# Waits carried by the instructions themselves, and passed waits left out, in a three-stage transformer block

**Profiler page.** How to read it: one execution, slowest core, us unless ns; L and a number is a source line. 1 busy time by engine, 2 the same in 40 slices (tenths; PEclk the granted TensorE clock), 3 DMA queues, 4 the chain that set the end, 5 groups by cost and what they waited for, 6 DMA issues and landing times.

```text
span 146.4 us, 2901 instructions; the slowest of 8 cores (143.5 to 146.4 us)
## 1 busy us (share of the span) xinstructions
PE 118.6 (81%) x542; PEld 88.7 (61%) x542; DVE 108.4 (74%) x373; ACT 86.4 (59%) x225; POOL 76.4 (52%) x101
## 2 busy tenths in 40 slices
PE   5759839999696879998959598965996798979744
PEld 2258627886484448876728474843764686568443
DVE  0268997699799989978574696953895299998941
ACT  4033544787776444424959635399568987678420
POOL 3236872464189991579354446650222167867900
PEclk9999985799999999999999999999999999999968
DMA  4999970000000000000000000000000000000011
GB/s 84 197 302 323 318 265 1 2 4 0 0 4 0 0 0 0 7 2 0 0 0 0 4 0 0 0 2 0 4 2 0 2 0 2 0 4 4 0 36 36
DMA packets 2321, 5.89 MB, mean 40 GB/s; under 512 B 256, under 2 KB 1024, under 8 KB 2304
## 3 DMA queue, kind: packets, MB, share of 16 engines
q1 hardware_dynamic: 2304, 5.71, 13.5%
HBM read 5.45 MB, written 0.26 MB: 39 GB/s over the span
## 4 chain that ended last, share of the span: by engine, by line
PE 40%; issue 21%; DVE 17%; ACT 12%; DMA 5%; POOL 2%; DVEq 1%; SPq 1%; ACTq 0%; POOLq 0%
PE h L778 10%; PE h L779 8%; PE h L780 8%; DMA w_raw<-w 5%; ACT gate L752 5%; DVE gated L1121 3%; DVE w_l L953 2%; ACT L752 2%; PE bank_S L888 2%; PE bank_S L818 1%; DVE gated L1115 1%; ACT L745 1%; ACT w_raw L745 1%; DVE g_sum L1151 1%; DVE chosen L1058 1%
## 5 line engine op out<-in xcount | busy, mean ns | idle before, releaser
L778 PE MATMUL h<-w_h,xT_h 128*128 128x512 f32 x96 | 43.3, 451 | 6.4 <-DVE gated L1121 2.9
L752 ACT ACTIVATE gate<-h 128x256 f32<-128x256 f32 x96 | 35.4, 382 | 17.6 <-PE h L780 17.0
L615 POOL TENSOR_TENSOR gated<-gated 128x512 f32<-128x512 f32 x27 | 34.6, 1284 | 12.8 <-ACT gated L724 6.1
L779 PE MATMUL h<-w_l,xT_h 128*128 128x512 f32 x96 | 39.1, 407 | 0.0
L780 PE MATMUL h<-w_h,xT_l 128*128 128x512 f32 x96 | 38.9, 405 | 0.0
L1121 DVE SCALAR_TENSOR_TENSOR gated<-h,comb,gate 128x256 f32<-128x256 f32 x56 | 25.4, 471 | 6.2 <-ACT gate L752 5.9
L778 PEld LDWEIGHTS h<-w_h,xT_h 128*128 128x128 f32 x96 | 19.0, 198 | 12.5 <-issue 9.8
L780 PEld LDWEIGHTS h<-w_h,xT_l 128*128 128x128 f32 x96 | 18.8, 196 | 4.6
L779 PEld LDWEIGHTS h<-w_l,xT_h 128*128 128x128 f32 x96 | 18.9, 197 | 2.2
L1115 DVE TENSOR_TENSOR gated<-h,gate 128x256 f32<-128x256 f32 x40 | 16.1, 415 | 4.6 <-ACT gate L752 4.6
L724 ACT ACTIVATE gated<-gated,comb 128x256 f32<-128x256 f32 x34 | 16.5, 504 | 3.8 <-DVE comb_sum L1105 3.6
(11 more groups left out here) (200 smaller groups left out, 221.0 us busy)
## 6 DMA issues: line engine op xcount, KB each, us to landing
w_raw<-w SPq DMA_DIRECT2D x8, 512.0 KB, 10.2
params_rows<-params SPq DMA_DIRECT2D x1, 641.0 KB, 15.2
ident_x<-x SPq DMA_DIRECT2D x1, 256.0 KB, 13.6
out<-ident_x SPq DMA_DIRECT2D x4, 64.0 KB, 1.6
ident_x<-x SPq DMA_DIRECT2D x1, 200.0 KB, 2.8
ident_x<-x SPq DMA_DIRECT2D x1, 128.0 KB, 9.8
```

Source lines behind the costliest of these rows:

```text
L615: ins = pool.tensor_tensor(g[:, 0:2, :], g[:, 0:2, :], g[:, e:e + 2, :], ALU.add)
L752: act.activation(gate[:, b % RING, :], h_bank[b % RING][:, H:2 * H], ACT.Sigmoid).then_inc(gate_done, 1)
L778: pe.matmul(dst, a_h, b_h, start=True, stop=False)
L779: pe.matmul(dst, a_h, b_l, start=False, stop=False)
```

**Timings so far.**

| | us |
|---|---|
| time, median of 3 runs | 148.53 (147.91 to 148.8) |
| profiled execution, span of the slowest core (core 4) | 146.4 |
| spans of the 8 cores | 143.5 to 146.4 |
| PE busy, 542 matmuls | 118.6 (81%) |
| DVE busy, 373 instructions | 108.4 (74%) |
| ACT busy, 225 instructions | 86.4 (59%) |
| POOL busy, 101 instructions | 76.4 (52%) |
| instructions in all, waits and branches among them | 2901 |
| chain that ended last, by engine | PE 40%, issue 21%, DVE 17%, ACT 12%, DMA 5% |

**Computes.**

```python
def ffn(x):                                    # E = 8 experts, H = 256, the best 2 of 8 count
    scores = softmax(x @ Wg.T)
    val, idx = top_k(scores, 2)
    val = val / (val.sum(-1) + 1e-9)
    comb = (one_hot(idx, E) * val[..., None]).sum(-2)
    for e in range(E):
        a, b = split(x @ W1[e].T + b1[e], 2)
        out += ((a * sigmoid(b)) @ Wo.T + bo) * comb[..., e:e + 1]
    return out

x = x + 0.5 * ffn(layernorm(x))
x = x + attention(layernorm(x))                # causal; layer norm of (out + v), then Wfc and bfc
x = x + 0.5 * ffn(layernorm(x))
```

**Patch.** Waits ride on the instructions.

A helper remembers, for each engine, the highest value of each semaphore that the engine has waited for, and leaves a wait out where that value covers it. Of the waits that are left, one is put on the instruction that needs it; where there are several, the others stay separate instructions ahead of it. The order of the waits of one instruction changes with this in some places. All engines but the DMA queue's own do so. No arithmetic, no tile and no place in the order of work is changed.

```diff
+class Waits:
+    def __init__(self, eng):
+        self.eng, self.passed = eng, {}
+    def due(self, sem, value):
+        if self.passed.get(sem.name, 0) >= value:
+            return False
+        self.passed[sem.name] = value
+        return True
+    def wait_ge(self, sem, value):
+        if self.due(sem, value):
+            self.eng.wait_ge(sem, value)
+    def _wait_ge(self, ins, sem, value):
+        if self.due(sem, value):
+            ins._wait_ge(sem, value)
+        return ins
...
             def gates(b):
-                act.wait_ge(h_done, b + 1)
-                act.activation(gate[:, b % RING, :], h_bank[b % RING][:, H:2 * H], ACT.Sigmoid).then_inc(gate_done, 1)
+                wait._wait_ge(act.activation(gate[:, b % RING, :], h_bank[b % RING][:, H:2 * H], ACT.Sigmoid),
+                        h_done, b + 1).then_inc(gate_done, 1)
...
             def exps(j, c):
-                act.wait_ge(max_done, j + 1)
-                act.activation(probs[:, j, 4 * c * P:4 * c * P + w], bank[BANK["sc", j, c]][:, 0:w], ACT.Exp,
-                               bias=neg_max[:, j:j + 1],
-                               accum_out=row_sum[:, j, c:c + 1]).then_inc(read_out[BANK["sc", j, c]], 1)
+                wait._wait_ge(act.activation(probs[:, j, 4 * c * P:4 * c * P + w], bank[BANK["sc", j, c]][:, 0:w], ACT.Exp,
+                                       bias=neg_max[:, j:j + 1], accum_out=row_sum[:, j, c:c + 1]),
+                        max_done, j + 1).then_inc(read_out[BANK["sc", j, c]], 1)
...
             def experts(b):
                 r, e = BEATS[b]
-                if b >= RING:
-                    pe.wait_ge(gated_done, b - RING + 1)
-                if r == 0:
-                    pe.wait_ge(*((low_pool, LOW_POOL.index(e) + 1) if e in LOW_POOL else (low_dve, LOW_DVE.index(e) + 1)))
-                if r in FIRST_ROWS and e == 0:
-                    unit_read(pe, "xT", norm_of_row(r))
-                product(h_bank[b % RING][:, :], xT_h[:, r, :], xT_l[:, r, :], w1_h[:, e, :], w1_l[:, e, :])\
-                    .then_inc(h_done, 1)
+                to = h_bank[b % RING][:, :]
+                if r in FIRST_ROWS and e == 0:
+                    wait.wait_ge(*free("xT", norm_of_row(r)))
+                if r == 0:
+                    wait.wait_ge(*((low_pool, LOW_POOL.index(e) + 1) if e in LOW_POOL else (low_dve, LOW_DVE.index(e) + 1)))
+                ins = pe.matmul(to, xT_h[:, r, :], w1_h[:, e, :], start=True, stop=False)
+                if b >= RING:
+                    wait._wait_ge(ins, gated_done, b - RING + 1)
+                pe.matmul(to, xT_h[:, r, :], w1_l[:, e, :], start=False, stop=False)
+                pe.matmul(to, xT_l[:, r, :], w1_h[:, e, :], start=False, stop=True).then_inc(h_done, 1)
...
             def weigh_5(g):
                 lo, hi = FFN_GROUPS[g]
-                chain.after("z_den", g)
-                chain.step(dve.reciprocal(z_inv[:, lo:hi], z_den[:, lo:hi]), "z_inv", g)
+                chain.step(wait._wait_ge(dve.reciprocal(z_inv[:, lo:hi], z_den[:, lo:hi]), *chain.of("z_den", g)), "z_inv", g)
...
             def gate_products(b):
...
-                dve.wait_ge(gate_done, b + 1)
-                dve.scalar_tensor_tensor(out=gated[:, r % G_RING, e, :], in0=h_bank[b % RING][:, 0:H],
-                                         scalar=comb[:, r, e:e + 1], in1=gate[:, b % RING, :],
-                                         op0=ALU.mult, op1=ALU.mult).then_inc(gated_done, 1)
+                wait._wait_ge(dve.scalar_tensor_tensor(out=gated[:, r % G_RING, e, :], in0=h_bank[b % RING][:, 0:H],
+                                                 scalar=comb[:, r, e:e + 1], in1=gate[:, b % RING, :],
+                                                 op0=ALU.mult, op1=ALU.mult), gate_done, b + 1).then_inc(gated_done, 1)
```

More of the change, by code:

```diff
@@ L374, in step, with of @@
         self.count[name] = self.n
-    def after(self, *name):
-        self.eng.wait_ge(self.sem, self.count[name])
+    def of(self, *name):
+        return self.sem, self.count[name]
 def stages_of(line):
@@ L559, in _, with rstd @@
         def _(pool):
[L560 to L566, removed]
+            wait, chain = Waits(pool), Chain(pool_chain)
+            def rstd(mv, var, result, lo, hi, stat, n, done):
+                add = pool.tensor_tensor(var[:, lo:hi], mv[:, lo:hi, 1], ln_eps[:, 0:hi - lo], ALU.add)
+                chain.step(wait._wait_ge(add, stat, n), "var")
+                power = pool.tensor_tensor(result[:, lo:hi], var[:, lo:hi], minus_half[:, 0:hi - lo], ALU.pow)
+                wait._wait_ge(power, *chain.of("var")).then_inc(done, 1)
@@ L596, in sums @@
                 g = gated[:, 0:MACRO].rearrange("p t e h -> p t (e h)")
                 scaled = [n + 1 for n, (r, e2) in enumerate(RAW_BEATS) if r < MACRO and e2 < e + 2]
+                if e > 2:
+                    wait.wait_ge(*chain.of("sums", e - 2))
                 if scaled:
[L600 to L604, removed]
+                    wait.wait_ge(scaled_done, max(scaled))
@@ L606, in tile_sums @@
+                ins = pool.tensor_tensor(g[:, :, 0:2 * H], g[:, :, 0:2 * H], g[:, :, e * H:(e + 2) * H], ALU.add)
+                chain.step(wait._wait_ge(ins, gated_done, beat_of(MACRO - 1, e + 1) + 1), "sums", e)
             def tile_sums(r, e):
                 g = gated[:, r % G_RING]
-                pool.wait_ge(gated_done, beat_of(r, e + 1) + 1)
+                if e > 2:
+                    wait.wait_ge(*chain.of("tile_sums", r, e - 2))
                 if RAW_E[r] and (e == 2 or RAW_E[r] > e):
-                    pool.wait_ge(scaled_done, RAW_BEATS.index((r, min(RAW_E[r], e + 2) - 1)) + 1)
@@ L613, in tile_sums @@
-                if e > 2:
-                    chain.after("tile_sums", r, e - 2)
+                    wait.wait_ge(scaled_done, RAW_BEATS.index((r, min(RAW_E[r], e + 2) - 1)) + 1)
                 ins = pool.tensor_tensor(g[:, 0:2, :], g[:, 0:2, :], g[:, e:e + 2, :], ALU.add)
+                wait._wait_ge(ins, gated_done, beat_of(r, e + 1) + 1)
                 if e == E - 2 and r in TOTAL_DVE:
@@ L718, in scaled @@
                 act.activation(beta_rows[:, :], ident, ACT.Identity, bias=cols[:, 1:2], scale=0.0).then_inc(sq_scaled, 1)
             def weigh_raw(r, e):
[L722 to L725, removed]
+                wait.wait_ge(gated_done, beat_of(r, e) + 1)
@@ L727, in sigmoids @@
+                wait._wait_ge(act.activation(gated[:, r % G_RING, e, :], gated[:, r % G_RING, e, :], ACT.Copy,
+                                       scale=comb[:, r, e:e + 1]), comb_done, group_of_row(r) + 1).then_inc(scaled_done, 1)
             def sigmoids(g):
                 lo, hi = FFN_GROUPS[g]
-                act.wait_ge(below_done, g + 1)
-                act.activation(sig_pos[:, lo:hi, :], below_max[:, lo:hi, :], ACT.Sigmoid)
+                wait._wait_ge(act.activation(sig_pos[:, lo:hi, :], below_max[:, lo:hi, :], ACT.Sigmoid), below_done, g + 1)
@@ L766, in _ @@
         def _(pe):
+            wait = Waits(pe)
             def begin(*unit):
                 if USE[unit]:
-                    pe.wait_ge(read_out[BANK[unit]], USE[unit])
+                    wait.wait_ge(read_out[BANK[unit]], USE[unit])
                 return bank[BANK[unit]]
@@ L774, in end @@
                 ins.then_inc(written[BANK[unit]], 1)
[L776 to L780, removed]
             def xT(g):
                 lo, hi = NORM_GROUPS[g]
-                pe.wait_ge(f_xn, g + 1)
                 to = begin("xT", g)
                 for r in range(lo, hi):
-                    last = pe.transpose(to[:, (r - lo) * P:(r - lo + 1) * P], xn[:, r, :], ident)
+                    last = wait._wait_ge(pe.transpose(to[:, (r - lo) * P:(r - lo + 1) * P], xn[:, r, :], ident), f_xn, g + 1)
                 end(last, "xT", g)
@@ L792, in router @@
                 lo, hi = FFN_GROUPS[g]
-                for n in sorted({norm_of_row(r) for r in range(lo, hi)}):
-                    unit_read(pe, "xT", n)
-                pe.wait_ge(wg_ready, 1)
+                wait.wait_ge(wg_ready, 1)
                 to = begin("lg", g)
@@ L799, in router @@
                     at = (r - lo) * 2 * E
-                    pe.matmul(to[:, at:at + 2 * E], xT_h[:, r, :], wg_hl[:, :], start=True, stop=False)
+                    wait._wait_ge(pe.matmul(to[:, at:at + 2 * E], xT_h[:, r, :], wg_hl[:, :], start=True, stop=False),
+                            *free("xT", norm_of_row(r)))
                     last = pe.matmul(to[:, at:at + E], xT_l[:, r, :], wg_hl[:, 0:E], start=False, stop=True)
@@ L848, in qv_of @@
                     if t % 2 == 0:
-                        pe.matmul(to[:, at:at + P], wqk[:, :], aT_rows[:, t, :], start=True, stop=True)
+                        wait._wait_ge(pe.matmul(to[:, at:at + P], wqk[:, :], aT_rows[:, t, :], start=True, stop=True),
+                                *free("aT", a))
                         at += P
```

(140 more changed lines are left out.)

252 lines of the change are left out of this document (114 added, 138 removed).

**Effect.** New time over old: 0.9594, so faster.

| | before | after |
|---|---|---|
| time, median | 148.67 us (147.91 to 149.36) | 142.46 us (141.94 to 143.63) |
| ratio to before, 95% interval | | 0.9594 [0.9542, 0.9646] |
| profiled execution, slowest core | 146.4 us (core 4) | 140.8 us (core 2) |
| instructions of that core | 2901 | 2047 |
| separate wait instructions of a core on PE, DVE, ACT, POOL | 304, 379, 247, 130 | 80, 46, 43, 37 |

The change saves 4.1%, 6.0 us by the ratio (0.0406 x 148.67). The engines execute the same number of instructions; the granted clock is no better (0.951 to 0.976 by core, against 0.953 to 1.000). Every ratio here is formed from fast executions alone, with the kernel before run again beside them; two of those later executions, at 150.83 and 151.80 us, are left out because the cores of one die had a granted clock of 0.80 to 0.84 in them.

What follows compares the result with a forecast made beforehand. No single engine was taken to bound the kernel; only issue time on the TensorE, ScalarE and VectorE chain could shrink. 2 us for handoffs and 0.7 us for table loads: 148.5 - 2.7 = 145.8 us, range 142.8 to 148.8 us.

Steps and rivals of the forecast that it cites:

- 0.01 to 0.03 us of each handoff: At every handoff between engines, the step from released wait to next instruction goes; 2 to 5 us if all on the chain.
- about 180 handoffs: On the chain that ended last, 31 us of issue time at some 0.17 us per handoff.
- The table load: Ahead of exp, the load could run during the wait for the maximum; up to 1.3 us go, 0.7 us counted.
- Passed waits are free: On TensorE, leaving out already passed waits gains nothing: matmuls start 0.24 us apart across one, against 0.23 us within a beat.
- The loop of TensorE, ScalarE and VectorE: The chain that ended last passes round these three engines, with 21% of it, 31 us of 146.4, issue time.
- The other side, a worse rhythm: VectorE or ScalarE order their shared loop worse; some ten 0.2 us losses give 150.5 us; slower by over 1%: chance 0.09.

**Why the time fell by more than twice what was predicted.**

**The main cause.** An instruction that carries the wait that releases it starts 33 to 55 ns after its producer's end on VectorE, ScalarE and TensorE; with a separate wait ahead of it, it started 97 to 146 ns after. On GpSimd it is 78 against 143 ns. The kernel fell from 148.67 to 142.46 us (ratio 0.9594 [0.9542, 0.9646]), and with the waits carried but none left out it still came to 0.9642, while with waits left out but none carried it stood at 0.9986 [0.9957, 1.0015]. The sum, from variants that carried more and more waits: leaving out 0.1%; the wait of attention's exp 1.2% (1.8 us); the three waits of each beat 0.5% (0.7 us); all other waits 2.2% (3.3 us).

**The step that failed: "0.01 to 0.03 us of each handoff".** The prediction reasoned that most of a handoff is the producer's write and the signal, and that only the step from the released wait to the next instruction goes. The mechanism was right, and its size was three times too small or more: 60 to 91 ns go, 60 of ScalarE's 97 ns and 91 of the 146 ahead of a matmul. The prediction said that no row shows this, but the trace of before does record the wait instructions, here TensorE's and VectorE's of the beats on core 4 (length in ns, smallest/median/largest):

```profile
L908 PEldq EVENT_SEMAPHORE  x92: 51/51/51, 15.7 to 134.5; - x92
L1120 DVEq EVENT_SEMAPHORE  x56: 21/21/21, 33.8 to 131.0; - x56
```

The wait before a weight load began 40 ns after its producer's end and ran for 51 ns, and the load began 25 ns after it; on VectorE the wait began 37 ns after the producer's end, ran for 21 ns, and the instruction began 45 ns later (medians of the 8 cores). What follows the 40 and 37 ns, 76 and 66 ns, is about what goes (63 and 69 ns).

**The count, "about 180 handoffs", was too high.** It divided all 31 us of issue time on the chain by 0.17 us. But 17.7 us of them are 31 stretches of over 0.26 us each, while a handoff with one wait took 0.10 to 0.15 us. One of the two rows that the price was read from was no handoff either: in the 0.24 us of issue ahead of a sigmoid (`gate`), ScalarE was working on something else, as the timeline of that place shows (core 4):

```profile
52.45 0.38 ACT L680 ACTIVATE gT_rows<-bank_T 128x256 f32<-128x256 f32 x1 [0.53 <-PE bank_T L809]
52.73 0.38 ACT L752 ACTIVATE gate<-h 128x256 f32<-128x256 f32 x1
```

Where ScalarE did stand at this handoff, it took 97 ns. Without the 1.3 to 1.9 us of the table load, 4.1 to 4.7 us of the 6.0 remain for the handoffs, which are 60 to 70 handoffs of 65 to 70 ns (an estimate from the two). So two errors went in opposite directions: a price of 0.02 us where some 0.07 was right, and a count of 180. The prediction cut their product, 3.6 us, to 2 for what would not stay on the chain; measured are the 4.1 to 4.7 us. With the table load this put the result at 145.8 us, with 142.8 as the lower bound; 142.46 came out, 0.3 us below it.

**The table load was foreseen, and held back too much.** Five loads of exp's table had 1.3 us of idle time ahead of them, ended by the maximum that exp needs; the prediction counted 0.7 us of it. It was one load, the one ahead of the exp of attention's third tile, and all of its 1.28 us went: putting only the exp's wait back cost 1.3% (ratio 0.9725 against 0.9594), and carrying only the exp's gained 1.2%. The load is a ScalarE instruction with no wait of its own, placed directly ahead of the exp: a separate wait stands before both (the load began 0.08 us behind the maximum), and a carried one between them (the load began 1.4 us ahead of it). The Trainium skill, "ScalarE: Activation LUTs", section "What ACT_TABLE_LOAD costs", gives about 1283 ns for the load, which the trace agrees with (1283 ns), and a drain of about 1380 ns after it. The drain is not seen here: in the kernel before, the exp began 0.01 us after the load's end.

**Passed waits are free: right where the engine is busy, and wrong where it stands.** The prediction read this off two matmuls 0.24 us apart across a passed wait, while TensorE was still at work. Two waits in a row are as little as 106 ns apart on TensorE and 69 ns on VectorE, and where passed waits stood between the releasing one and its instruction, that time was paid: a matmul with two of them came 356 ns after ScalarE's result, and 144 ns after it once they were left out. The kernel that only leaves waits out, in the changed order, stood at 0.9986 all the same; that order made other handoffs longer, GpSimd's from one addition of the experts' products to the next by 61 ns (204 instead of 143). How much each of the two is worth was not tried apart.

**The loop of TensorE, ScalarE and VectorE: only partly.** The prediction spoke of the chain as a round of this loop. Carrying the three waits of each beat gave 0.7 us of 6. Beats 0 to 44 gained nothing, although TensorE did stand there: between beats 16 and 44 it was idle for 4.1 us in both kernels, in waits that gated products ended. VectorE, which makes them, was busy for 92% of that stretch before and 94% after. That it sets the pace there, so that a shorter handoff to or from it only moves the waiting, fits with this and was not tested. Most of the rest came in the attention part. There, bn_stats to bn_aggr to GpSimd's add and power to the normalisation is four handoffs in a row, shorter by 69, 65, 65 and 72 ns. Between beats 44 and 64, TensorE stood for 2.2 us in waits that attention's normalised rows ended while only the exp's and the beats' waits were carried, and for 1.6 us once all were. Which of the other steps carries how much was not tried one by one.

**The other side, a worse rhythm,** did not come about in the changed kernel: of the 192 normalisations of the 8 cores, 56 took over 0.8 us, against 0.34 to 0.35 at the median, before and after alike, and each of these ended 0.08 to 0.09 us after a GpSimd instruction. The changed kernel with only the beats' waits put back shows what one more such meeting costs: on each core the last normalisation of the mixture's input met a GpSimd addition and took 1.35 us instead of 0.42, and 1.5 us were lost. The Trainium skill, "SBUF — State Buffer", section "SBUF: two separate sides", says that VectorE and GpSimd share one pair of ports, and that of a GpSimd instruction and a VectorE instruction that uses the pair, the one that starts first holds it for its whole length. The trace agrees with that: the normalisation ended 0.08 us after the addition.

**What to carry to other kernels.**

Put the wait that comes last on the instruction itself; with a separate wait instruction each handoff at which an engine stood cost 60 to 91 ns more here, and the time gained came where short dependent operations follow one another, hardly in the loop of the beats, where VectorE was busy for over 90% of the time. Which wait is carried counts too: GpSimd's additions of the experts' products carried the wait for VectorE's products, but where their own previous addition ended last, they still started 143 ns after it instead of 78. And each further wait behind the one that releases cost 106 ns on TensorE, 69 ns on VectorE and 61 ns on GpSimd. Look also at what the compiler places between a separate wait and its instruction, a table load above all: carried by the instruction, the wait no longer holds the load back. Leaving out waits that have been passed was worth nothing by itself in this kernel.

**What the runs showed of the hardware.**

- A chain of dependent VectorE instructions has 34 ns between the end of one and the start of the next where the wait is carried, and 103 ns where it is separate. The Trainium skill, "Perfetto Trace Analysis", section "DVE / Act Engine Instruction (TENSOR_ADD, Activation, etc)", has an instruction wait for its semaphores in a queue behind the sequencer, which goes on to decode the next one. The trace agrees as far as the 34 ns against 103 go; the queue itself can't be seen in it.
- On TensorE, with a carried wait, the weight load and its matmul both start some 54 ns after the product that they wait for. With a separate one the weight load came at 116 and the matmul at 146 ns.
- The "issue" share of the chain fell by about 20 us while the span fell by 5.6 us. As a count of handoffs it misleads: before, 17.7 of its 30.5 us stood in 31 stretches of over 0.26 us each.
- VectorE's normalisation of 128x127 took 0.34 us at its median over its 96 instances, and 1.35 us when it started together with a GpSimd addition of 1.26 us; it then ended 0.08 us after that addition.
- A wait instruction ran for 51 ns on TensorE, 21 ns on VectorE and 17 ns on ScalarE and GpSimd. Where two followed each other at once, it was 106, 69, 55 and 61 ns from the start of one to the start of the next.
